# Order of work in the opening and in the last step of the first cross attention

## The edit

In the opening, the statistics of batch 2 are taken on DVE ahead of the loop, and each later batch one turn earlier. On GpSimd the inverse deviations of batch 2 and 3 come ahead of the weight chunks that they followed, and the loop goes by a chunk's low half, then an inverse deviation three batches on, then the next chunk's fold. In the last step of the cross attention TensorE does the output projection of step 30 first, then both next projections, then the transposes of step 31; before, it did one next projection, the transposes, the output projection of step 30, and after the loop the other next projection.

```diff
--- before.py
+++ after.py
@@ -542,9 +542,10 @@
                 stats(1)
                 rows(0)
                 rows(1)
+                stats(2)
                 for b in range(B):
-                    if b + 2 < B:
-                        stats(b + 2)
+                    if b + 3 < B:
+                        stats(b + 3)
                     if b in (2, 3):
                         keys_low(b)
                     low(b)
@@ -580,15 +581,18 @@
                 norm.inverse(e, 0)
                 norm.inverse(e, 1)
                 inverse(2)
+                norm.inverse(e, 2)
                 fold(0)
                 inverse(3)
                 fold(1)
                 low(0)
-                for b in range(2, B):
-                    norm.inverse(e, b)
-                    fold(b)
-                    low(b - 1)
-                low(B - 1)
+                norm.inverse(e, 3)
+                for c in range(1, B):
+                    low(c)
+                    if c + 3 < B:
+                        norm.inverse(e, c + 3)
+                    if c + 1 < B:
+                        fold(c + 1)
                 phase_end(e, name)
 
             return Phase(sp, pool, act, dve, pe)
@@ -853,11 +857,13 @@
                     if not last:
                         scores(i + 1)
                     else:
+                        out_proj(i - 1, 1 - s)
                         next_proj(0)
+                        next_proj(1)
                     p_tr(i)
                     if i in (29, 31):
                         turn(i, i - 28)
-                    if not first:
+                    if not first and not last:
                         out_proj(i - 1, 1 - s)
                 def next_proj(n):
 
@@ -867,7 +873,6 @@
                     self_proj_qk(e, 0, n)
 
                 in_order(e, NI, body, 24)
-                next_proj(1)
                 out_proj(NI - 1, (NI - 1) % 2)
                 phase_end(e, name)
```

## The program it belongs to

```python
def _layernorm(x, axis=-1, eps=1e-05):
    m = jnp.mean(x, axis=axis, keepdims=True)
    v = jnp.var(x, axis=axis, keepdims=True)
    return (x - m) / jnp.sqrt(v + eps)
...
x = x + jnp.tanh(g_xattn[0]) * _L0_xattn_ref(_layernorm(x, axis=-1), ctx_2048, ...)
x = x + jnp.tanh(g_ffn[0]) * _L0_ffn_ref(_layernorm(x, axis=-1), ...)
x = x + jnp.tanh(g_xattn[1]) * _L1_xattn_ref(_layernorm(x, axis=-1), ctx_2048, ...)
x = x + jnp.tanh(g_ffn[1]) * _L1_ffn_ref(_layernorm(x, axis=-1), ...)
return x
```

## Baseline

| what | us |
|---|---|
| median of 3 runs (1808.27 to 1815.24) | 1808.29 |
| profiled execution, its own time | 1810.08 |
| profiled execution, its span in the trace | 1808.3 |
| TensorE busy in the span | 1702.6 (94%) |
| ScalarE busy | 1316.5 (73%) |
| DVE busy | 1103.2 (61%) |
| GpSimd busy | 1092.6 (60%) |

### Its profile

The page is one execution under the profiler, slowest core; times in us unless marked ns, Lnnn a source line. Parts: engine busy times, 40 slices in busy tenths (PEclk is TensorE's granted clock), DMA queues, the critical chain, the costliest instruction groups (busy, mean ns, idle before and its releaser), DMA issues.

```text
span 1808.3 us, 36021 instructions
## 1 busy us (share of the span) xinstructions
PE 1702.6 (94%) x11392; PEld 1546.0 (85%) x11392; DVE 1103.2 (61%) x3103; ACT 1316.5 (73%) x4275; POOL 1092.6 (60%) x1223
## 2 busy tenths in 40 slices
PE   5899998799999999999988978999999999999898
PEld 3788887698999999999977877898888888888897
DVE  4577768577766666667767784555555555565322
ACT  5677777598888888888855646888888888888311
POOL 4455546899998889899823134544444444554454
PEclk8899999899999999999989999999999999999998
DMA  4111201100000000000002100000000000000000
GB/s 141 53 41 34 69 27 59 36 19 13 25 13 19 19 19 13 19 13 19 13 32 72 29 11 15 9 8 12 9 12 8 13 9 18 14 18 11 9 19 24
DMA packets 32843, 45.90 MB, mean 25 GB/s; under 512 B 5264, under 2 KB 21904, under 8 KB 32656
## 3 DMA queue, kind: packets, MB, share of 16 engines
q1 hardware_dynamic: 32656, 43.59, 8.0%
HBM read 39.39 MB, written 4.19 MB: 24 GB/s over the span
## 4 chain that ended last, share of the span: by engine, by line
PE 62%; ACT 16%; DVE 7%; issue 7%; POOL 6%; DMA 1%; SPq 0%; POOLq 0%; DVEq 0%; ACTq 0%
PE pS L1106 4%; PE pF L292 4%; ACT pA L1670 4%; PE pF L294 4%; PE pF L293 4%; PE pA L292 3%; PE pA L294 3%; PE pA L293 3%; PE pA L621 3%; PE pA L622 3%; PE pA L623 3%; PE pO L1125 3%; PE pF L822 3%; ACT x_P L1892 3%; ACT x_P L1900 2%
## 5 line engine op out<-in xcount | busy, mean ns | idle before, releaser
L292 PE MATMUL pA<-Wh,XTh 128*128 128x512 f32 (+1 forms) x512 | 219.3, 428 | 5.0 <-DVE f_kT L1379 1.6
L1527 POOL TENSOR_TENSOR f_sw<-f_sw,f_sin 128x512 f32<-128x512 f32 x128 | 181.9, 1421 | 36.0 <-ACT f_sw L1236 36.0
L294 PE MATMUL pA<-Wh,XTl 128*128 128x512 f32 (+1 forms) x512 | 188.0, 367 | 0.0
L293 PE MATMUL pA<-Wl,XTh 128*128 128x512 f32 (+1 forms) x512 | 187.6, 366 | 0.0
L1236 ACT ACTIVATE f_sw<-pA 64x512 f32<-64x512 f32 x256 | 151.8, 593 | 34.6 <-PE pA L623 30.7
L1530 POOL TENSOR_TENSOR f_sw<-f_sw,f_RB 128x512 f32<-128x512 f32 x128 | 169.5, 1324 | 10.0
L287 POOL TENSOR_TENSOR Wl<-RAW,Wh 128x384 fp32r<-128x384 f32 (+3 forms) x72 | 75.6, 1050 | 165.4 <-ACT Wh L280 152.1
L621 PE MATMUL pA<-XTh,Wh 128*128 128x256 f32 x512 | 164.1, 320 | 5.3 <-DVE f_qT L1379 5.3
L1892 ACT ACTIVATE x_P<-x_P,x_nm 128x192 f32<-128x192 f32 (+1 forms) x256 | 127.9, 505 | 39.2 <-DVE x_nm L1977 39.2
L622 PE MATMUL pA<-XTl,Wh 128*128 128x256 f32 x512 | 145.9, 285 | 0.0
L623 PE MATMUL pA<-XTh,Wl 128*128 128x256 f32 x512 | 145.9, 285 | 0.0
(11 more groups left out here) (308 smaller groups left out, 6202.4 us busy)
## 6 DMA issues: line engine op xcount, KB each, us to landing
RAW<-in_w_f SPq DMA_DIRECT2D x32, 256.0 KB, 2.6
RAW<-in_w_x SPq DMA_DIRECT2D x32, 192.0 KB, 2.4
RAW<-in_w_x SPq DMA_DIRECT2D x32, 160.0 KB, 2.2
x_base<-in_w_x0b SPq DMA_DIRECT2D x20, 192.0 KB, 2.5
RAW<-in_w_ff SPq DMA_DIRECT2D x8, 288.0 KB, 2.7
R<-in_x SPq DMA_DIRECT2D x4, 512.0 KB, 7.1
x_spill<-R SPq DMA_DIRECT2D x8, 256.0 KB, 2.0
RAW<-in_w_moe SPq DMA_DIRECT2D x8, 256.0 KB, 2.6
```

The costliest lines, as they stand in the source:

```text
L292: e.matmul(o, ah, bh, start=first, stop=False)
L293: e.matmul(o, ah, bl, start=False, stop=False)
L294: return e.matmul(o, al, bh, start=False, stop=last)
L1527: e.tensor_tensor(y, y, bc(sind[:, :], 1, 2), ALU.mult).then_inc(q["swm"], 1)
```

## On the chip

The kernel needs nearly the same time, 0.27% less.

The kernel after the change takes 1803.92 us (median of 15 runs, 1802.28 to 1808.02) against 1808.60 us before (15 runs, 1806.78 to 1815.24). The ratio is 0.9973 with a 95% interval of 0.9965 to 0.9981: 3.4 to 6.3 us less, with 4.7 us between the medians.

What follows compares the result with a forecast made beforehand. GpSimd's order was taken to bind the opening: 5.6 and 1.5 us saved, against 1.4 and perhaps 1 lost, expected 4.5 sooner. With 0.3 from the last step, 1808.3 - 4.8 = 1803.5 us, range 1800 to 1807.

Steps and rivals of the forecast that it cites:

- A round of the opening: GpSimd's loop in the opening: copy, fold and low half in series, some 5 us, becomes about 3.6, saving 5.6 over four rounds.
- The norm statistics: Opening: the norm statistics sit inside the wait for a chunk's base copy and cost nothing there.
- The rounds without a fold: End of GpSimd's opening loop: the rounds that have no fold give about 1.5 us more.
- The first fold: GpSimd in the opening: it waits for the third batch's inverse, 1.4 us later, a loss that busy ScalarE passes on.
- The parameter copies: End of the opening: small copies behind the last chunk, whose landing SyncE awaits, may keep another 1 us of the gain.
- The last step: Cross attention's end: output projection starts at 321.3, not 324.72; put at 0.3 us, 2 us sooner if the clock holds.

## Looking back

### Why the total was right, though a step failed and two terms were mis-sized

The change to the opening gives the gain. With it alone the kernel took 1805.46 us against 1809.43 on the same chip; with the new last step alone 1808.99, a ratio of 0.9997 (0.9988 to 1.0005). With the whole change the medians differ by 4.7 us, where 4.8 were forecast, and the first matmul behind the opening starts at 50.20 us instead of 54.31. Some of that is scatter from ahead of the edits: counted from the end of GpSimd's third inverse for the keys, the matmul comes after 29.29 us instead of 34.02, 4.73 us sooner. Two chains were cut. One is copy, fold and low half in series, each chunk's copy held up by the low half behind the next chunk's fold; writing the low half ahead of that fold, alone, brought 2.84 us. The other is the norm, whose statistics, inverse, rows and transposes stood ahead of the last chunks on ScalarE; taking statistics and inverses early, alone, brought 2.20 us.

Point by point:

- "A round of the opening is copy, fold and low half in series, 5 us; it becomes about 3.6, four times, which gives 5.6 us." The mechanism is right and the term was too large. The four rounds with a fold took 5.02, 5.05, 4.97 and 4.19 us before, from the low half of chunk 0 to that of chunk 4 (the last fold is of a smaller chunk, 0.46 us and not 1.00). The same low halves come 3.76, 3.76, 3.64 and 3.86 us apart after. That is 19.23 against 15.02 us: 4.2 us and not 5.6. In the new order one of the four folds falls behind this stretch, so the split from the next term is by chunks and not exact; the sum of the two is.
- "The norm statistics sit inside the copy's wait and cost nothing there." This step failed. With statistics and inverse deviations moved early, and the low halves left behind the next folds, the opening took 51.90 us, not 54.31, though the folds stayed 5.0 us apart. Their instructions did fit into the wait on GpSimd, as the timeline showed. What was overlooked is who waits for their results. In the rounds without a fold ScalarE must first take the transposed rows of the last batch, and the low half of the last chunk waited 2.82 us for ScalarE. With the low halves moved alone the opening took 51.98 us: the prediction's mechanism by itself is worth 2.84 of the 4.73 us, and in the rounds without a fold that kernel took 1.5 us more than before.
- "The rounds without a fold give about 1.5 us more." They gave 2.8: from the low half of chunk 4 to that of chunk 7 it was 9.90 us before (42.79 to 52.69) and 7.12 after (40.66 to 47.78). It is the norm's: with the norm early alone this stretch was 5.40 us, with the low halves moved alone 11.39. Both terms together gave 7.0 us where 7.1 were forecast. The forecast put all of it down to the chain of copy, fold and low half, which by itself brought 2.84 us; the norm, put at nothing, brought the rest. So that the sum came out was luck.
- "The first fold comes 1.4 us later." Right: in the trace after, GpSimd was done with the keys' inverse at 20.91 (19.89 + 1.02), where the old order starts the fold; it started at 22.34, behind the inverse of batch 2.
- "The parameter copies may keep another 1 us." Right: DVE ended at 48.91 and the next phase began at 50.20, a gap of 1.29 us, where it was 0.11 before the change (DVE's last row ended at 53.51 + 0.69 = 54.20, the phase began at 54.31). With two of these copies issued ahead of the chunks the gap was 0.11 us again.
- "The last step gives 0.3 us, or 2 us if the clock holds." The numbers came near, but the second is the clock's and not the reordering's. TensorE was idle for 4.46 us ahead of the output projection, the granted clock was 0.50, the 1.2 GHz level, and the projection took 3.75 us; from the sum to the next phase's first copy it was 13.02 us against 12.84. In one run of the new order TensorE was idle for only 2.27 us there, the clock stayed at 1.00 (2.4 GHz), the projection took 1.97 us, and the stretch 10.77 us. But the old order, in a run whose clock was down for a shorter time, took 11.80 us, and the new order at the same readings of the clock 12.27. At a like clock no run shows a gain of the new order. Why the clock stayed up in the one run is open: there TensorE had worked at 0.50 from 306 to 310 and ran out of work only 1.4 us ahead of the sum, not 3.6.

The Trainium skill, TensorE: Matmul & The Clock Gate, in "Part 1: The HAM clock gate (the "warmup" mystery)", says that the array's clock is halved after idleness and comes back with activity, with a moment of change that varies from run to run. The traces agree: idle for 4.46 us it stood at 0.50, idle for 2.27 us it stayed at 1.00, with the same instructions.

### What to carry to other kernels

An instruction that fits into another's wait is free on its own engine only: follow its result to the engine that reads it before calling it free, above all in the last rounds, where the first chain ends and the second shows. When a serial loop over two buffers is cut, look at what else arrives at the barrier, since a small copy that was hidden can be the next thing that ends the phase. Compare two orders of TensorE's work only where the granted clock reads alike: here the clock was worth 2 us of a stretch of 13, and the order nothing that a trace shows. To weigh an edit by a trace, count from a row that the edit can't have moved: this took 1.4 us of scatter out of the openings.

### What the runs showed of the hardware

Two parameter copies, of 4 and 8 KB, ended a phase: SyncE issued the second at 47.54 us, and its wait for the landing was 2.2 us in the table of waits. The same 2.2 us stood there before, hidden by other engines:

```profile
SPq L118 <- DMA before<-in_earlier: 2.2, 1, 2.2
```

The Trainium skill, DMA: Bandwidth & Descriptors, in "Anatomy of one DMA — SWDGE (gpsimd) path", gives a fixed cost of about 2.0 us for a transfer whatever its size, most of it the confirmation that the data has landed. It speaks of copies issued by GpSimd; this wait of 2.2 us, on a copy issued by SyncE, is near it.

The seven profiled runs spend 1473.3 to 1476.2 us in the part behind the first cross attention, whose code is the same in all: 3 us of scatter, as much as most of the effects studied here. For a change of a quarter of a per cent the trace's own stretch is the better witness, and the medians need a dozen runs.
